# Column tiles of 32, one inverse product for each image half, and a running sum of squares on GpSimd

### What does this kernel compute?

```python
# --- layer 0 ---
xf = jnp.fft.rfft2(_gn(x), s)           # _gn: 32 groups of 6 channels
kf = jnp.fft.rfft2(k[0], s)             # k: 192 filters of 55 x 55
y = jnp.fft.irfft2(xf * kf[None], s)
x = x + y[..., Kh//2:Kh//2+H, Kw//2:Kw//2+W] + bias * _gn(x)
# --- layer 1 ---
x = x + attention(_gn(x))               # mean and variance of x over each group
```

### Which lines change?

The Toeplitz product of a frequency took all 64 images as one weight matrix of 64 columns, two frequencies side by side. Now it takes 32 images (half p of the batch) as a weight of 32 columns, and four frequencies stand side by side on four quarters of the partitions: 88 products of 32 columns in place of 42 of 64. The copy from PSUM reads 4 or 3 such units in one instruction, 6 in place of 12 for a channel. VectorE transposes a channel in four pieces of 128 x 896 in place of two of 128 x 1344. The inverse needs no accumulation: one product of 64 columns for each image half, on its own half of the partitions, in place of two accumulated products of 112 columns. The images' two halves therefore stand on partitions 0 to 55 and 64 to 119, and each load and store of an image becomes two. ScalarE takes one more of the six forward copies in full, VectorE one less. The squares of six channels are added up by GpSimd, and VectorE sums them once for a group in place of once for a channel. The orders of the pieces are changed to suit. The diff, cut:

```diff
-KP = 2 * H
+KP = HALF + H
-UH = U // 2
-VP = W // 2
-PITCH = 96
+QUARTER = 32
+U_PER = [11, 11, 10, 10]
+U_FROM = [0, 11, 22, 32]
+UQ = max(U_PER)
+VD = W // 4
 
 A_UNITS = [3, 3, 3, 3, 2, 2]
...
-B_UNITS = [4, 4, 4, 3, 3, 3]
-DVE_A = (0, 1, 2)
+B_UNITS = [4, 4, 3]
+DVE_A = (0, 1)
-PE_STEP = "B0 A0 B1 D0 A1 B2 D1 A2 B3 A3 D2 B4 A4 B5 A5 D3".split()
-PE_MEAN = "B0 A0 B1 D0 A1 B2 D1 A2 M0 B3 A3 D2 B4 A4 B5 A5 D3".split()
-PE_LAST = "B0 A0 B1 D0 A1 S0 B2 D1 A2 B3 A3 D2 B4 A4 B5 A5 D3".split()
-ACT_STEP = "B0 A0 Q0 B1 A1 B2 A2 B3 A3 B4 A4 B5 A5".split()
-ACT_MEAN = "B0 A0 Q0 B1 A1 B2 A2 B3 A3 V0 B4 A4 B5 A5".split()
-DVE_STEP = "T0 A0 T1 D0 A1 N0 D1 A2 R0 N1 S0 D2 N2 D3".split()
-DVE_MEAN = "T0 A0 T1 N0 D0 A1 N1 D1 A2 V0 R0 D2 S0 Y0 D3".split()
-DVE_LAST = "T0 A0 T1 D0 A1 D1 A2 W0 R0 S0 D2 D3".split()
-assert sum(B_UNITS) == UH and 2 * UH == U and 2 * sum(A_UNITS) == HB
+PE_STEP = "B0 A0 B1 D0 A1 D1 B2 A2 D2 B3 A3 D3 B4 A4 B5 A5".split()
+PE_MEAN = "B0 A0 B1 D0 A1 D1 B2 A2 D2 B3 A3 M0 D3 B4 A4 B5 A5".split()
+PE_LAST = "B0 A0 B1 D0 A1 S0 D1 B2 A2 D2 B3 A3 D3 B4 A4 B5 A5".split()
+ACT_STEP = "B0 A0 B1 A1 Q0 B2 A2 B3 A3 B4 A4 B5 A5".split()
+ACT_MEAN = "B0 A0 B1 A1 Q0 B2 A2 B3 A3 B4 A4 V0 B5 A5".split()
+DVE_STEP = "H0 H1 A0 S0 A1 D0 N0 D1 G0 D2 N1 D3 G1 R0 N2".split()
+DVE_MEAN = "H0 H1 A0 N0 A1 D0 N1 D1 G0 D2 V0 D3 G1 R0 Y0".split()
+DVE_LAST = "H0 H1 A0 S0 A1 D0 W0 D1 G0 D2 D3 G1 R0".split()
+assert sum(U_PER) == U and sum(B_UNITS) == UQ and 2 * UQ <= QUARTER and 2 * sum(A_UNITS) == HB
...
-        prod = sb("prod", [128, 2, VP, PITCH])
-        prodT = sb("prodT", [128, VP, PITCH // 32, 32])
+        prod = sb("prod", [128, 2, W, QUARTER])
+        prodT = sb("prodT", [128, 2, W, HB])
...
-        inv = sb("inv", [128, 4, KP])
-        mask = sb("mask", [KP, 4])
+        inv = sb("inv", [128, HALF])
...
         rs = sb("rs", [KP, CI, 2, HB])
         square = sb("square", [KP, HB, W])
+        energy = sb("energy", [KP, HB, W])
         pa, pb, pd, pm = ps("pa", 2), ps("pb", PB_BANKS), ps("pd", 2), ps("pm", 1)
         const_in, cleared = sem("const_in"), sem("cleared")
...
                 def load_x(slot, c, channel):
-                    sp.dma_start(x[0:KP, slot, c, 0:HB * W], d["x"][channel].rearrange("p h b w -> (p h) (b w)"))\
-                        .then_inc(x_in[slot], 16)
+                    for p in range(2):
+                        sp.dma_start(x[HALF * p:HALF * p + H, slot, c, 0:HB * W],
+                                     d["x"][channel, p].rearrange("h b w -> h (b w)")).then_inc(x_in[slot], 16)
 
...
                     if live(it, n - 2):
-                        os, oc = divmod((n - 2) % CI, CG)
                         sp.wait_ge(d_add, (it * CI + n - 1) * ND)
-                        sp.dma_start(x1[channel - 2].rearrange("p h b w -> (p h) (b w)"), x[0:KP, os, oc, 0:HB * W])\
-                            .then_inc(stored[n % 2], 16)
+                        for p in range(2):
+                            sp.dma_start(x1[channel - 2, p].rearrange("h b w -> h (b w)"),
+                                         x[HALF * p:HALF * p + H, os, oc, 0:HB * W]).then_inc(stored[p][n % 2], 16)
+                    if live(it, n - 3):
+                        old = (n - 3) % CI
+                        if old % CG == CG - 1:
+                            sp.wait_ge(sq_summed, it * 2 + (n - 3) // CG + 1)
+                        else:
+                            sp.wait_ge(summed, channel - 2)
+                        for p in range(2):
+                            sp.dma_start(rsum[channel - 3, :, p].rearrange("a h b -> h a b"), rs[HALF * p:HALF * p + H, old])\
+                                .then_inc(sums_out[(n - 1) % 2], 16)
                     if c == 4 and live(it, n + 2):
                         load_below(1 - s, it * 2 + n // CG + 2)
-                    if live(it, n - 2):
+                    if live(it, n - 2 + CI) and live(it, n - 2):
                         sp.wait_ge(summed, channel - 1)
-                        sp.wait_ge(sq_summed, channel - 1)
-                        sp.dma_start(rsum[channel - 2].rearrange("a p h b -> (p h) a b"), rs[:, os * CG + oc])\
-                            .then_inc(sums_out[n % 2], 16)
-                        if live(it, n - 2 + CI):
-                            sp.wait_ge(stored[n % 2], 16 * (it * (CI // 2) + (n - 2) // 2 + 1))
-                            wait(sp, sums_out[(n - 1) % 2], 16 * (it * (CI // 2) + (n - 3) // 2 + 1))
-                            load_x(os, oc, channel - 2 + CI)
+                        sp.wait_ge(squared, channel - 1)
+                        for p in range(2):
+                            sp.wait_ge(stored[p][n % 2], 16 * (it * (CI // 2) + (n - 2) // 2 + 1))
+                        load_x(os, oc, channel - 2 + CI)
 
                 sp.wait_ge(toep_clear, NT)
                 for n in range(2):
                     load_toep(n, n)
                 load_below(0, 1)
...
@@ -463,13 +479,27 @@
                         return
                     par = n % NT
                     upper, lower = toep[0:W, par], toep[HALF:HALF + W, par]
+                    wait(pool, gathered, (it * 2 + (n - 4) // CG) * (CG - 1) + (n - 4) % CG)
                     pool.wait_ge(toep_in[par], 32 * (it * (CI // NT) + n // NT + 1))
                     nc.gpsimd.tensor_tensor(lower[:, :, :, 0], upper[:, :, :, 1],
                                             minus[0:W].rearrange("p (u v) -> p u v", u=1).broadcast_to([W, U, W]), ALU.mult)\
                         .then_inc(toep_made, 1)
                     nc.gpsimd.tensor_copy(lower[:, :, :, 1], upper[:, :, :, 0]).then_inc(toep_made, 1)
 
-                run(pool, step)
+                def gather(it, n):
+
+                    if not live(it, n) or n % CG == 0:
+                        return
+                    if live(it, n + 3):
+                        pool.wait_ge(toep_made, 2 * (it * CI + n + 4))
+                    pool.wait_ge(squared, it * CI + n + 1)
+                    nc.gpsimd.tensor_tensor(energy[:], energy[:], square[:], ALU.add).then_inc(gathered, 1)
+
+                def both(it, n):
...
-                    for r in range(B_UNITS[k]):
-                        for half in range(2):
-                            u = UH * half + sum(B_UNITS[:k]) + r
-                            mm = pe.matmul(pb[HALF * half:HALF * half + B, k % PB_BANKS, 2 * W * r:2 * W * r + 2 * W],
-                                           xhat[0:KT, par, u, :], toep[0:KT, at, u].rearrange("p v r -> p (v r)"),
+                    p, t = divmod(k, len(B_UNITS))
+                    for r in range(B_UNITS[t]):
+                        for q in range(4):
+                            u = U_FROM[q] + min(sum(B_UNITS[:t]) + r, U_PER[q] - 1)
+                            mm = pe.matmul(pb[QUARTER * q:QUARTER * q + HB, k % PB_BANKS, 2 * W * r:2 * W * r + 2 * W],
+                                           xhat[0:KT, par, u, HB * p:HB * p + HB], toep[0:KT, at, u].rearrange("p v r -> p (v r)"),
                                            start=True, stop=True)
...
-                    part, vh = divmod(k, 2)
-                    pe.wait_ge(turned, (it * CI + n) * 2 + part + 1)
+                    pe.wait_ge(turned, (it * CI + n) * 4 + 3 + k // 2)
                     wait(pe, d_add, (it * CI + n) * ND + k - 1)
-                    for r in range(2):
-                        mm = pe.matmul(pd[0:KP, k % 2, 0:VP // 2 * HB], inv[:, 2 * vh + r, :],
-                                       prodT[:, VP // 2 * part:VP // 2 * part + VP // 2, vh + r, :],
-                                       start=(r == 0), stop=(r == 1))
+                    for p in range(2):
+                        mm = pe.matmul(pd[HALF * p:HALF * p + HALF, k % 2, 0:VD * HB], inv[:],
+                                       prodT[:, p, VD * k:VD * k + VD, :], start=True, stop=True)
                     mm.then_inc(d_mm, 1)
...
                         act.wait_ge(scale_out, it * 2 + n // CG + 1)
-                        wait(act, turned, (it * CI + n - 1) * 2)
+                    if t == 0:
+                        wait(act, turned, (it * CI + n - 1) * 4 + 2 * p + 2)
                     act.wait_ge(b_mm, (it * CI + n) * NBU + k + 1)
-                    size, u0 = B_UNITS[k], sum(B_UNITS[:k])
-                    for vh in range(2):
-                        src = pb[:, k % PB_BANKS, 0:2 * W * size].rearrange("p (u a v r) -> p a v r u", u=size, a=2, r=2)[:, vh]
-                        dst = prod[:, n % 2, :, 0:84].rearrange("p v (a r u) -> p a v r u", a=2, r=2)[:, vh, :, :, u0:u0 + size]
-                        ins = nc.scalar.activation(dst, src, ACT.Copy, scale=scale_of[:, s:s + 1])
-                    ins.then_inc(b_out, 1)
+                    size, i0 = B_UNITS[t], sum(B_UNITS[:t])
+                    src = pb[:, k % PB_BANKS, 0:2 * W * size].rearrange("p (u v r) -> p v r u", u=size, r=2)
```

(118 more changed lines are left out.)

28 lines of the change are left out of this document (16 added, 12 removed).

### What does the profiler show before the change?

One profiled execution on the slowest core, in us unless ns is written; L12 is line 12 of the kernel. 1 busy time (PEld: TensorE's weight loads), 2 busy tenths in 40 slices (PEclk: granted clock), 3 DMA queues, 4 the chain that ended last, 5 costly groups with the idle time before them and its releaser, 6 DMA issues. The chain is left out here.

```text
span 5893.9 us, 129292 instructions
## 1 busy us (share of the span) xinstructions
PE 4964.9 (84%) x46030; PEld 3804.1 (65%) x46030; DVE 4651.2 (79%) x6465; ACT 3878.5 (66%) x11442; POOL 2481.6 (42%) x1776
## 2 busy tenths in 40 slices
PE   4899989999888999999999999587878787878786
PEld 2566666666556666666666666577777777777775
DVE  3688788788778788788788788677787878777777
ACT  2677777777677777777777777465656565656553
POOL 2333333333333333333333333565555555555652
PEclk7999999999999999999999999788888888888887
DMA  4688778878778888778778885766666666666663
GB/s 132 113 153 153 144 146 150 148 146 152 143 143 152 147 150 151 147 144 154 145 146 150 147 154 100 139 146 151 143 148 149 147 150 147 149 148 148 142 151 106
DMA packets 1278144, 851.00 MB, mean 144 GB/s; under 512 B 1207839, under 2 KB 1208729, under 8 KB 1276848
## 3 DMA queue, kind: packets, MB, share of 16 engines
q1 hardware_dynamic: 1277456, 841.77, 71.9%
HBM read 517.98 MB, written 320.95 MB: 142 GB/s over the span
## 5 line engine op out<-in xcount | busy, mean ns | idle before, releaser
L588 ACT ACTIVATE c_xhat<-c_pa 64x252 f32<-64x252 f32 (+1 forms) x3456 | 1388.5, 402 | 580.4 <-PE c_pa L490 550.9
L467 POOL TENSOR_TENSOR c_toep<-c_toep,c_minus 56x2352 f32<-56x2352 f32 x192 | 790.5, 4117 | 2280.8 <-DMA c_toep<-khat 2280.8
L520 PE MATMUL c_pd<-c_prodT,c_inv 128*112 128x448 f32 x3072 | 1388.1, 575 | 131.4 <-DVE c_prodT L707 131.4
L490 PE MATMUL c_pa<-c_fwd,s_x 114*64 114x168 f32 x12288 | 1126.3, 315 | 28.6 <-DMA s_x<-c_below 25.8
L603 ACT ACTIVATE c_prod<-c_pb,c_scale_of 128x224 f32<-128x224 f32 (+1 forms) x2304 | 891.8, 448 | 390.9 <-PE c_pb L507 377.0
L507 PEld LDWEIGHTS c_pb<-c_toep,c_xhat 120*64 120x64 f32 x16128 | 859.0, 138 | 412.8 <-issue 399.4
L507 PE MATMUL c_pb<-c_toep,c_xhat 120*64 120x112 f32 x16128 | 1006.6, 264 | 139.0 <-ACT c_xhat L588 100.0
L1047 PE MATMUL t_psum<-t_weights,t_xT 112*96 112x140 f32 x7168 | 1094.6, 300 | 1.6 <-ACT t_vfeat L1175 0.9
L490 PEld LDWEIGHTS c_pa<-c_fwd,s_x 114*64 114x64 f32 x12288 | 826.7, 139 | 303.1 <-issue 273.5
L1047 PEld LDWEIGHTS t_psum<-t_weights,t_xT 112*96 112x96 f32 x7168 | 949.3, 176 | 7.5 <-issue 1.3
L520 PEld LDWEIGHTS c_pd<-c_prodT,c_inv 128*112 128x112 f32 x3072 | 494.0, 181 | 609.3 <-issue 554.0
(11 more groups left out here) (138 smaller groups left out, 5203.3 us busy)
## 6 DMA issues: line engine op xcount, KB each, us to landing
c_toep<-khat SPq DMA_DIRECT2D x192, 882.0 KB
s_x<-in_x SPq DMA_DIRECT2D x192, 784.0 KB, 5.9
x<-s_x SPq DMA_DIRECT2D x192, 784.0 KB, 11.1
t_x<-x SPq DMA_DIRECT2D x128, 672.0 KB, 5.5
out<-t_x SPq DMA_DIRECT2D x128, 672.0 KB, 4.0
t_x<-x SPq DMA_DIRECT2D x128, 504.0 KB, 4.5
out<-t_x SPq DMA_DIRECT2D x128, 504.0 KB, 4.9
c_toep<-khat SPq DMA_DIRECT2D x192, 147.0 KB
```

The source lines that it names most:

```text
L467: nc.gpsimd.tensor_tensor(lower[:, :, :, 0], upper[:, :, :, 1], minus[0:W].rearrange("p (u v) -> p u v", u=1).broadcast_to([W, U, W]), ALU ...
L490: mm = pe.matmul(pa[HALF * j:HALF * j + HALF, k % 2, 4 * U * r:4 * U * r + 4 * U], x[0:KX, s, c, b0:b0 + HALF], fwd[:], start=True, stop=True)
L520: mm = pe.matmul(pd[0:KP, k % 2, 0:VP // 2 * HB], inv[:, 2 * vh + r, :], prodT[:, VP // 2 * part:VP // 2 * part + VP // 2, vh + r, :], sta ...
L588: ins = nc.scalar.activation(dst, src, ACT.Copy)
```

### How fast was the old version?

| | before |
|---|---|
| time, median of 3 runs | 5882.56 us (5878.9 to 5889.47) |
| time of the profiled execution | 5895.68 us |
| its span | 5893.9 us |
| first and last start of a Toeplitz product (L507) | 169.3 and 3678.5 us |
| busy shares over the span | PE 84%, DVE 79%, ACT 66%, POOL 42% |
| mean granted TensorE clock | 0.922 |

### What did the forecast say?

TensorE was taken as the fullest engine; relieved, the transfers at 14.8 us a channel plus about 1.6 of waits give 16.4, 1.9 to 2.0 less. Over 192 channels some 380 us less: 5500 us, between 5340 and 5690.

### What happened to the run time?

The edit cost 5.5% of the run time.

The changed kernel takes 6210.44 us (median of 4 runs, 6198.52 to 6220.6) against 5883.51 us: the ratio is 1.0554 with a 95% interval of 1.0527 to 1.0582, 327 us slower. The profiled execution's span is 6196.7 us, its mean granted TensorE clock 0.864 in place of 0.922. The Toeplitz products start at 182.2 us (12.9 us later) and a channel then lasts 19.99 us in place of 18.44, taken over the 168 channels from the 13th to the 180th; the attention takes as long as before. So nearly all of it is in the convolution. Ratios are of executions in the chip's usual, fast state; one of the five of the last experiment ran slowly (6677.78 us at a clock of 0.627) and counts in no ratio.

The account below looks back on a forecast made before the run.

Parts of the forecast that it names:

- The failed step: Toeplitz products: 176 instructions in place of 84, at 31 ns each in place of 62, 0.3 us a channel more.
- GpSimd had room: Adding up the squares: GpSimd, busy 138.74 of 400 us, has room for its adds.
- TensorE as the limit: Convolution: TensorE is the fullest engine, 16.5 of 18.3 us a channel; relieving it gains 1.9 to 2.0 us a channel.
- TensorE was forecast at 13.2 us a channel: Convolution: inverse 3.6 us less and Toeplitz products 0.3 more bring TensorE to about 13.2 us a channel.
- The gain of the inverse: Inverse, 7.2 us a channel: its instructions run in pairs on two array halves, about half, so 3.6 us less.
- ScalarE's load: Convolution copies: ScalarE, 13.2 us a channel, gains two copies and loses the fixed cost of six: about even.
- the transfers would become the fullest: Convolution: transfers, 14.8 us a channel and not reduced, become the fullest; with about 1.6 us of waits, 16.4.
- The way to the slower side: Toeplitz products not sharing the array in four cost 54 ns: TensorE 17.2 us, channel 19.0, about 6020 us; slower 0.08.

Follow-up runs that it names:

- the last experiment: Changed kernel with wide Toeplitz products, GpSimd's adds cut to one element, and the third forward copy shared with VectorE again: 5902.24 us, ratio to before 1.0053.

### Why was the prediction wrong?

The forecast was 5500 us, faster; it became 6210.44, 327 us slower than before. The main cause is TensorE's supply of instructions. With the Toeplitz products split into narrow ones alone, in the kernel before and with nothing else changed, the time went from 5873.0 to 6160.5 us (ratio 1.0476, 1.0449 to 1.0502).

- **The failed step: twice as many product instructions were costed by their streaming time.** The prediction put 31 ns on each of 176 narrow instructions, half of a wide one's 62, and so 0.3 us a channel more. The streaming was right: with the split alone the products were busy 1058.7 us in place of 1006.6, 0.27 us a channel. (The support that was named for it, the attention's narrow products at 27 ns, was none: they stream 56 columns, these 112.) But an instruction must be there before it can stream. TensorE then stood still in mid-group 62 times in 168 of the 192 channels, 213 us in all, where the kernel before had no such pause, and each pause ended 1.65 us (median) after a block of code had come in; that it waited for this code is inferred from the timing. The attention's 1024 such instructions in a whole run could not show it. In the changed kernel, halving the number of instructions at the same streaming (with half of the frequencies left out) took away 229 us, and 75 of 80 pauses. The Trainium skill, "Runtime: NRT & Kernel Launch", section "Instruction fetch mechanics", says that code is refilled in blocks of 16 KiB and that crossing from one to the next is mostly hidden. The block size agrees with the trace (16,384 bytes); that it is hidden held for the kernel before, but not at this rate of instructions.
- **GpSimd had room, but it shares something with VectorE.** The step looked at GpSimd's busy time (138.74 of 400 us) and found place for its adds. In 30 of the 32 groups of channels one of these adds, of 4.0 us, held up an addition of VectorE that reads two operands in SBUF: the first step of the statistics took 3918 ns (median) in place of 215. It lies on the path from the statistics to the next group. With the adds shrunk to one element the kernel was 153 us faster; with the products made wide as well, 280 us in all. The Trainium skill, "SBUF — State Buffer", section "Who interferes with whom", states that a VectorE instruction with two inputs in SBUF contends with a GpSimd instruction that reads SBUF. The trace agrees: VectorE's transposes, with one input, kept their 1.10 us beside GpSimd. The kernel before could have shown it: its `c_chosen`, also a VectorE instruction with two inputs in SBUF, took 293 ns at the shortest and up to 2349 beside GpSimd's work on the Toeplitz matrices. Its line between 1000 and 1400 us, before:

```profile
L679 DVE TENSOR_TENSOR c_chosen<-c_mask,c_scale 112x128 f32<-112x128 f32 x4 | 6.6, 1657 | 0.1
```

- **TensorE as the limit was over-sized.** The step took TensorE's 16.5 of 18.3 us of busy time as the floor of a channel and, with it lowered, 1.9 us as the gain. With half of the inverse left out, and nothing else changed, the kernel before became 155 us faster, 0.8 us a channel. In its plain channels (the second of each group of six) ScalarE is busy for 13.1 of 16.55 us and waits for TensorE for 3.2; in the fourth channel of a group VectorE is busy for 17.0 of 17.3. That a part of the inverse stood in no wait that ends last is argued from these figures.
- **The clock had no term in the prediction.** TensorE was forecast at 13.2 us a channel and came out at 15.9. Of these, 4.2 were at half clock (0.9 before); with them halved it would be about 13.9, an estimate from the trace. So the sum of the work was near, and the clock took most of the relief back. The half inverse alone already brought the time at half clock from 5.6 to 13.4%. How much of it the kernel pays was not tried apart: by the same estimate at most 2.1 us a channel, if all of it lay on the path. It does not explain the narrow products, which alone made the kernel 288 us slower with 7.2% of the time at half clock.
- **The gain of the inverse is not to be seen even without the two losses.** With the products wide and the adds gone the time was 5930.9 us, still 0.9% over the kernel before, and with one forward copy moved from ScalarE back to VectorE 5902.2, 0.5% over. ScalarE's load had been taken as even; this copy back shortened the plain channels from 17.20 to 15.59 us (16.55 before). But two channels of each group of six then waited for transfers: VectorE for the images of the next group, 147.1 us in the whole run where the kernel before has none, and TensorE for the rows of means, 125.6 us in place of 25.8. That the transfers would become the fullest was foreseen, at 14.8 us a channel; the same bytes now keep them busy for 15.7 (0.85 of 18.51), and that they hold two channels of a group, rather than all, was not. Why they come later than before is only argued from the trace: the two halves of the stores of the sums keep SyncE for 2.5 us a channel in place of 0.35, its work is done in order, and with wide products and no adds it waits 112.7 of 400 us for stores to land, 0.6 before. In the 168 channels these two runs were at half clock for 25.9% and 22.9% of the time; which share of the missing gain is the clock's and which the transfers' stays open.
- **The way to the slower side was named with the wrong mechanism.** It was that the narrow products would not share the array in four (6020 us). They do share it: a group of 32 takes 0.9 us from its start to the next group's.

### What carries over to other kernels?

Count instructions as well as columns: on an engine that is near full, splitting products into narrow ones cost little in the array here (52 of 288 us) and still starved the engine of code, which the profile showed as idle time ended by "issue" in mid-group. Before an idle GpSimd gets work, look for short VectorE instructions on the critical path, those with two operands in SBUF first. And the busy share of the fullest engine is no floor to subtract from: leave half of its work out in the kernel before, and the time tells what is to be had.

### What did the runs show of the hardware that was not expected?

- With narrow products alone in the kernel before, a pause of TensorE in mid-group ends 1.65 us (median; 1.50 to 1.81 in 8 of 10) after the end of the transfer of a block of code, not with it; in the changed kernel 1.50 us (1.30 to 1.91). The pauses are 3.4 us long on average in the first (213.1 us for 62, transfers busy 0.73) and 2.2 in the second (174.9 us for 80, transfers busy 0.81).
- The stretches at half of TensorE's clock (1.2 in place of 2.4 GHz) do not go with the pauses. With narrow products alone, 213.1 us of pauses and the whole inverse, 7.2% of the time is at half clock; with wide products in the changed kernel, 3.1 us of pauses and half of the inverse's time, it is 25.4%. A group of 32 narrow instructions took 0.97 us at full clock and 1.72 at half.
- A store of a channel's sums kept SyncE for 0.345 us as one transfer of 112 partitions and for 1.23 us as each of two of 56 partitions, worked out from the mean of those issues in the two traces.
- Beside GpSimd a VectorE instruction with a single operand was lengthened too: `c_mv`, a TENSOR_SCALAR of 120 x 32, took 181 ns in the median of the changed kernel and up to 4020 ns where GpSimd worked on the Toeplitz matrices all the while (11 of 32).
